# Last attention of a four-layer model: split and stacked per four tiles by DMA, ones matmuls beside its scores, and silu on ACT in the feed-forward before it

### What is the reference?

```python
# layer 2, feed-forward: top 2 of 8 experts by a router, and 2 shared ones, each of 64 hidden
expert = lambda xf, w1, w3, w2: jax.nn.silu(xf @ w1) * (xf @ w3) @ w2
out = einsum('etd,te->td', routed, gates) + shared.sum(axis=0)

# layer 3, attention: 16 heads of 8 features, over x itself and over the context
q, k, v = split_heads(x @ Wqkv + bqkv);  ka, va = split_heads(ctx @ Wqkv_aux + bqkv_aux)
p  = softmax(q k' / sqrt(8));  pa = softmax(q ka' / sqrt(8))
gate = sigmoid(g)                       # one per head
out = (p v) * (1 - gate) + (pa va) * gate
y = out @ Wo + bo
```

### What does the change do?

**Attention.** Queries and keys are projected for four tiles at once into a layout with features on partitions (`tensor_prep3`: kind 0 turns the norm, Q3 and K3 are one 512-column matmul each, V3 four of 128), copied with bias by ACT, and split by GpSimd into three bf16 parts of 128 x 512 (`gpsimd_three_parts`). SyncE writes each part into its places by DMA: slot s of a head is partition s, s+8, s+16, ... of the stack, so a DMA goes from 128 partitions to 16, with 128 runs of 1 KB; a stack of 64 rows per head needs 16 or 13 such DMAs per q or k of a group pair. The context's keys are projected and stacked once, for all tiles. Maxima are split by GpSimd into a 128 x 128 block, turned by one transpose, copied by ACT and put into the stack by one DMA per tile. The value's gate and all biases are folded ahead of time (`vector_prep3`, `tensor_bias3`; `gpsimd_bias3` adds the bias to x). Scores run two tiles ahead of shifted scores. Matmuls of ones (`keep_busy`), whose results nobody reads, stand ahead of each group of shifted scores (256 columns), twice 512 at the fifth chunk, and ahead of the scores before tile 0. ACT instead of VectorE copies the sums. The hardware loop becomes straight code. Groups 0 and 1 and the context are projected during layer 2's feed-forward; groups 2 and 3 and three V3 during the attention. The transfer of f1 waits for the attention's end.

**Feed-forward.** ACT computes silu itself, VectorE has two ops per block (one for the shared), h2 has places for two groups' first blocks, and blocks 0 and 1 of the next group stand before the output matmuls.

```diff
+            spread_gate(0, 1)
             for g in range(4):
-                pe.wait_ge(gT2_done, g + 1)
-                for i in range(1, 5):
-                    n = 5 * g + i
-                    pe.matmul(SETS2[n % 2][2][:, :], pair_sel[:, PAIRS2[i], :], gT2[:, :], start=True, stop=True).then_inc(g2_in_psum, 1)
-                    if i == 4 and g < 3:
-                        turn_gates(g + 1)
-                    if n < 19:
-                        up(n + 1)
-                at_least(pe, x_updated, 5 * B + 4 * g)
+                up(5 * g + 2)
+                if g == 2:
+                    tensor_prep3(pe, 0, V3)
+                for i in range(2, 5):
+                    spread_gate(g, i)
+                    if i < 4:
+                        up(5 * g + i + 1)
+                    if i == 3 and g in (1, 2):
+                        tensor_prep3(pe, g - 1, 0)
+                if g in (1, 2):
...
+                        m = pe.matmul(MISC2[:, j * D:(j + 1) * D], h2[:, slot2(g, i), j * 128:(j + 1) * 128], w2_2[:, PAIRS2[i], :],
+                                      start=(i == 0), stop=(i == 4))
+                m.then_inc(out2_in_psum, 1)
+                if g in (1, 2):
+                    tensor_prep3(pe, g - 1, K3)
 
...
-                    at_least(dve, out2_in_psum, g)
-                    dve.scalar_tensor_tensor(h2[:, p, :], u, 0.5, b[:, :], ALU.mult, ALU.mult).then_inc(h2_done, 1)
+                    dve.tensor_tensor(h, u, b[:, :], ALU.mult).then_inc(h2_done, 1)
                 else:
                     linked(dve, dve.tensor_tensor(u, u, b[:, :], ALU.mult))
                     dve.wait_ge(g2_in_psum, 4 * g + i)
-                    dve.tensor_tensor(h2[:, p, :], u, gate[:, :], ALU.mult).then_inc(h2_done, 1)
+                    dve.tensor_tensor(h, u, gate[:, :], ALU.mult).then_inc(h2_done, 1)
 
             vector_g_stats(dve, 0, 12, 4 * B + 4)
...
-            def tanh(g, i):
+            def silu(g, i):
                 n = 5 * g + i
+                at_least(act, h2_done, n - 1)
                 act.wait_ge(ab2_in_psum, n + 1)
-                act.activation(th2[:, n % 2, :], SETS2[n % 2][0][:, :], ACT.Tanh, scale=0.5).then_inc(tanh2_done, 1)
+                act.activation(th2[:, n % 2, :], SETS2[n % 2][0][:, :], ACT.Silu).then_inc(silu2_done, 1)
 
             for g in range(4):
...
+        def tensor_aux3(pe):
+            pe.wait_ge(late_loaded, LATE_LOADS * 16)
+            pe.wait_ge(g_xnT_done, 12)
+            pe.wait_ge(ahead_step, 7)
+            for n, (psum, lo, hi) in enumerate(KA_PIECES3):
+                pe.matmul(psum[:, 0:hi - lo], wqk3[:, 2, :], ctx_flat[:, lo:hi], start=True, stop=True).then_inc(prep3_in_psum, 1)
+            for n in range(4):
+                pe.wait_ge(prep3_done, n + 1)
+                for j in range(4):
+                    m = pe.matmul(VA_BANK3[n][0:T, j * D:(j + 1) * D], ctxT[:, 4 * n + j, :], wv3[:, 1, :], start=True, stop=True)
+                m.then_inc(prep3_in_psum, 1)
+
...
+            def scores_shifted(b, j):
 
                 half, aux, odd = CHUNKS3[j]
                 p, n = 64 * odd, (T if aux else 128)
-                k = (kaT3 if aux else kT3)[:, u]
-                if j < 2:
-                    at_least(pe, o3_done, b)
-                else:
-                    pe.wait_ge(exp3_done, 8 * b + j - 1)
+                at_least(pe, exp3_done, 8 * b + j - 1)
+                if j == 4:
+                    keep_busy(pe, EXP_RING3[j % 2], 2)
+                keep_busy(pe, EXP_RING3[j % 2], 1, 256)
                 for i in range(4):
                     c = 4 * half + i
-                    m = pe.matmul(EXP_RING3[j % 2][0:n, i * 128:(i + 1) * 128], k[p:p + MAXES3, c, 0:n], qmT3[p:p + MAXES3, c, :],
+                    m = pe.matmul(EXP_RING3[j % 2][0:n, i * 128:(i + 1) * 128], keys3(b, aux, p, ROWS3, c), queries3(b, p, ROWS3, c),
                                   start=True, stop=True)
                 m.then_inc(sT3_in_psum, 1)
 
...
+            def turn_maxima(b):
+
+                pe.wait_ge(maxsplit3_done, b + 1)
+                at_least(pe, x_updated, 6 * B + b - 2 if b >= 2 else 0)
+                pe.transpose(MAXT3, mcol3[:, b % 2, :], ident_b[:, :]).then_inc(mT3_in_psum, 1)
+
+            def turn_back(b):
+
                 pe.wait_ge(ovT3_done, 2 * b + 2)
                 for aux in range(2):
                     for i in range(4):
                         m = pe.transpose(SUMS3[aux][:, i * 128:(i + 1) * 128], ovT3[:, aux, i, :], ident[:, :])
-                m.then_inc(av3_in_psum, 1)
-                if more >= 2:
-                    turn(b + 2, u, 2, (t3_done, t + o + 2))
-            over_tiles(pe, tile, 2)
-            pe.wait_ge(o3_done, B)
-            pe.transpose(T0[1][:, 0:128], o3[:, :], ident[:, :]).then_inc(t3_in_psum, 1)
-            output(B - 1, 5 * B)
+                m.then_inc(back3_in_psum, 1)
+
...
+        def vector_prep3(dve):
+            dve.wait_ge(tanh_done, 3)
+            dve.wait_ge(late_loaded, LATE_LOADS * 16)
+            dve.tensor_scalar(gate3[:, H3:2 * H3 + 1], g3_tanh[:, :], 0.5, 0.5, ALU.mult, ALU.add)
+            linked(dve, dve.tensor_tensor(bvd3[:, :], b3c[:, 4:5], b3c[:, 3:4], ALU.subtract))
+            linked(dve, dve.tensor_scalar(gate3[:, 0:H3], gate3[:, H3:2 * H3], -1.0, 1.0, ALU.mult, ALU.add))
+            w = wv3[:, :, :].rearrange("p a (h d) -> p (a h) d", d=8)
+            dve.tensor_tensor(w, w, gate3[:, 0:2 * H3].unsqueeze(2).to_broadcast([128, 2 * H3, 8]), ALU.mult)
+            dve.scalar_tensor_tensor(bvc3[:, :], bvd3[:, :], gate3[:, 2 * H3:2 * H3 + 1], b3c[:, 3:4], ALU.mult, ALU.add).then_inc(ahead_step, 1)
+            dve.wait_ge(ahead_step, 4)
+            dve.tensor_copy(bias0[:, :], bank[1][0:1, 0:D]).then_inc(ahead_step, 1)
+            dve.wait_ge(ahead_step, 6)
+            dve.tensor_scalar(out_bias3[:, :], bank[1][:, D:2 * D], tg[:, 3:4], None, ALU.mult).then_inc(ahead_step, 1)
+
+        def tensor_bias3(pe):
+            pe.wait_ge(ahead_step, 3)
+            pe.matmul(bank[1][0:1, 0:D], bvc3[:, :], wo3[:, :], start=True, stop=False)
+            pe.matmul(bank[1][0:1, 0:D], ones_row[:, 0:1], bo3[:, :], start=False, stop=True).then_inc(ahead_step, 1)
+            pe.wait_ge(ahead_step, 5)
+            pe.matmul(bank[1][:, D:2 * D], ones_row[:, :], bias0[:, :], start=True, stop=True).then_inc(ahead_step, 1)
+            pe.wait_ge(ahead_step, 7)
+
...
+        def gpsimd_three_parts(pool, x, parts):
+
+            pooled(pool, pool.tensor_copy(parts[0], x))
+            pooled(pool, pool.tensor_tensor(x, x, parts[0], ALU.subtract))
+            pooled(pool, pool.tensor_copy(parts[1], x))
+            return pool.tensor_tensor(parts[2], x, parts[1], ALU.subtract)
...
+        def gpsimd_split3(pool, g, kind):
+            pool.wait_ge(prep3_done, block3(g, kind))
+            if kind == Q3:
+                if g == 0:
+                    pool.wait_ge(aux3_loaded, AUX_LOADS)
+                else:
+                    pool.wait_ge(stack3_loaded[g - 1], STACK_LOADS[g - 1])
+            gpsimd_three_parts(pool, tmp512[:, kind - 1, :], [qkP3[:, kind - 1, i, :] for i in range(3)]).then_inc(pool3_done, 1)
+
+        def gpsimd_bias3(pool, g):
+            x4 = X[:, 4 * g:4 * g + 4, :]
+            pool.wait_ge(g_xn_done, 4 * (12 + g + 1))
+            pool.tensor_tensor(x4, x4, out_bias3[:, :].unsqueeze(1).to_broadcast([128, 4, D]), ALU.add).then_inc(pool3_done, 1)
 
...
+        def sync_stack3(sp, g, kind):
+            dst = (qS3, kS3)[kind - 1][g % 2]
+            if kind == Q3:
+                if g == 1:
+                    sp.wait_ge(x_updated, 6 * B)
+                if g >= 2:
+                    sp.wait_ge(sT3_in_psum, 8 * 4 * (g - 1))
+                sp.dma_start(slot3(dst, MAX3), constant3(0, 512)).then_inc(stack3_loaded[g], 16)
+            elif g < 2:
+                sp.dma_start(slot3(dst, MAX3), constant3(1, 512)).then_inc(stack3_loaded[g], 16)
+            if g < 2:
+                sp.dma_start(slot3(dst, ZERO3), constant3(0, 512)).then_inc(stack3_loaded[g], 16)
+            sp.wait_ge(pool3_done, halves3(g, kind))
+            for part, slots in enumerate((Q_SLOTS3, K_SLOTS3)[kind - 1]):
+                for s_ in slots:
+                    sp.dma_start(slot3(dst, s_), qkP3[:, kind - 1, part, :]).then_inc(stack3_loaded[g], 16)
+
+        def sync_maxrows3(sp, b):
+            sp.wait_ge(mT3_done, b + 1)
+            sp.dma_start(slot3(qS3[b // 4 % 2], MAX3)[:, :, b % 4 * 128:(b % 4 + 1) * 128], mT3[:, b % 2, :]).then_inc(maxrows_loaded[b % 2], 16)
+
...
@@ -2262,7 +2328,8 @@
             if LAST_STAGE >= 2:
                 sync_moe0(sp)
             if LAST_STAGE >= 8:
-                sp.wait_ge(x_updated, 6 * B)
+                sync_attn3(sp)
+                sp.wait_ge(x_updated, 7 * B)
```

842 lines of the change are left out of this document (418 added, 424 removed).

### What did one profiled run look like?

How to read it: one execution, slowest core, us unless ns; L and a number is a source line. 1 busy time by engine, 2 the same in 40 slices (tenths; PEclk the granted TensorE clock), 3 DMA queues, 4 the chain that set the end, 5 groups by cost and what they waited for, 6 DMA issues and landing times.

```text
span 966.5 us, 16047 instructions
## 1 busy us (share of the span) xinstructions
PE 761.1 (79%) x6006; PEld 524.4 (54%) x6007; DVE 537.1 (56%) x1396; ACT 340.0 (35%) x685; POOL 269.7 (28%) x496
## 2 busy tenths in 40 slices
PE   4899999998566938446867985899998889986776
PEld 3566666665415725314553434677776667753664
DVE  2356655655522016597665661667677876636463
ACT  1444344433203310143301111355455654531244
POOL 2132333233160044101030005636354654201030
PEclk8999999999857975576959996576678986755589
DMA  8600000000111310000000002000000000000001
GB/s 258 207 2 0 1 1 1 1 1 1 41 44 46 113 38 22 1 0 1 1 0 1 1 0 88 1 1 3 0 0 0 0 0 1 2 1 1 1 1 45
DMA packets 21076, 22.39 MB, mean 23 GB/s; under 512 B 5286, under 2 KB 18075, under 8 KB 20636
## 3 DMA queue, kind: packets, MB, share of 16 engines
q1 hardware_dynamic: 18698, 19.06, 6.2%
q0 software_dynamic: 1024, 2.10, 0.7%
q10 hardware_dynamic: 1298, 0.47, 0.2%
HBM read 17.43 MB, written 4.19 MB: 22 GB/s over the span
## 4 chain that ended last, share of the span: by engine, by line
PE 39%; DVE 15%; issue 8%; ACT 6%; POOL 3%; another core or an unknown queue 1%; DMA 0%; DVEq 0%; POOLq 0%
PE bank L1723 5%; PE bank L1750 4%; PE bank L1709 3%; PE bank L1822 3%; PE bank L1535 2%; PE bank L1562 2%; PE bank L1735 2%; PE bank L1050 2%; PE bank L2095 2%; PE bank L1040 2%; ACT area_b L1936 2%; DVE mx L1854 1%; ACT area_b L1960 1%; PE bank L1199 1%
## 5 line engine op out<-in xcount | busy, mean ns | idle before, releaser
L1960 ACT ACTIVATE area_b<-bank 128x512 f32<-128x512 f32 (+1 forms) x128 | 72.8, 594 | 51.4 <-PE bank L1750 50.6
L1854 DVE TENSOR_REDUCE mx<-bank 128x4 f32<-128x512 f32 (+1 forms) x128 | 70.1, 579 | 27.3 <-PE bank L1735 26.7
L821 ACT ACTIVATE area_a<-area_a 128x512 f32<-128x512 f32 (+1 forms) x48 | 26.9, 562 | 121.2 <-DVE area_a L735 121.2
L1723 PE MATMUL bank<-area_b,area_a 77*32 77x128 f32 (+1 forms) x1024 | 62.4, 386 | 0.1
L613 PEld LDWEIGHTS bank<-area_a 128*128 128x128 f32 x384 | 46.7, 191 | 24.7 <-issue 24.7
L1750 PE MATMUL bank<-area_b,area_a 54*77 54x128 bf16 (+1 forms) x512 | 56.6, 251 | 4.4 <-ACT area_b L1960 4.1
L909 POOL TENSOR_TENSOR area_a<-area_a,rs 128x512 f32<-128x512 f32 (+1 forms) x48 | 40.9, 881 | 62.9 <-DVE rs L744 62.9
L613 PE MATMUL bank<-area_a 128*128 128x128 f32 x384 | 53.5, 283 | 0.0
L1750 PEld LDWEIGHTS bank<-area_b,area_a 54*77 54x77 bf16 (+1 forms) x512 | 37.0, 121 | 26.8 <-ACT area_b L1960 12.6
L1735 PE MATMUL bank<-area_a,area_b 48*128 48x77 bf16 (+1 forms) x512 | 40.8, 223 | 11.8 <-ACT area_b L1936 10.3
L2013 POOL TENSOR_TENSOR area_b<-qk,zero 128x256 bf16<-128x256 f32 (+1 forms) x32 | 23.0, 718 | 93.3 <-DVE ka L1836 93.3
(11 more groups left out here) (353 smaller groups left out, 1747.1 us busy)
## 6 DMA issues: line engine op xcount, KB each, us to landing
area_b<-in_w SPq DMA_DIRECT2D x16, 256.0 KB, 4.9
f<-in_f SPq DMA_DIRECT2D x1, 2048.0 KB
area_a<-in_f SPq DMA_DIRECT2D x1, 2048.0 KB, 7.9
x_slots<-XN SPq DMA_DIRECT2D x1, 1024.0 KB, 7.1
area_b<-x_slots SPq DMA_DIRECT2D x8, 128.0 KB, 2.3
y_slots<-area_b SPq DMA_DIRECT2D x8, 128.0 KB, 1.8
out<-X SPq DMA_DIRECT2D x1, 1024.0 KB, 4.2
X<-in_x SPq DMA_DIRECT2D x1, 896.0 KB, 11.8
```

What stands on the lines that cost most here:

```text
L1723: m = pe.matmul(SUMS3[aux][32 * j:32 * j + 32, i * 128:(i + 1) * 128], v[:, u, 4 * i + j, :], e[:, 4 * i + j, :], start=True, stop=True)
L1854: dve.tensor_reduce(mx3[:, aux, heads3(half, odd)], SCORES_RING3[j % 2][:, 0:4 * n].rearrange("p (h k) -> p h k", k=n), AX.X, ALU.max, neg ...
L1960: act.activation((ea3 if aux else em3)[:, heads3(half, odd), :], EXP_RING3[j % 2][0:n, :].rearrange("p (h q) -> p h q", q=128), ACT.Exp, s ...
```

### How fast was the old version?

| | |
|---|---|
| median of 3 runs | 965.6 us |
| the profiled execution, its own time | 968.4 us |
| its span, first to last instruction | 966.5 us |
| TensorE busy | 761.1 us, 79% |
| VectorE, ACT, GpSimd busy | 537.1, 340.0, 269.7 us |
| mean granted TensorE clock | 0.802 |

### What did the forecast say?

It took each attention tile as a chain with no engine full, TensorE bounding at the low clock. Terms -89.2, +3.5 and +1.6 made -84.1: 884.3 us for the profiled execution, 2.8 less for the median, 882; range 864 to 932.

### Faster or slower?

Change in run time: -7.2%.

The changed kernel takes 898.2 us (median of four runs, 892.7 to 906.5), the kernel before 964.3 (median of four, 962.5 to 970.1). The ratio is 0.9285, 95% interval 0.9231 to 0.9339. The profiled execution took 892.67 us (span 890.9, mean granted clock 0.864) against 968.43 (966.5, 0.802): 75.8 saved where the sum had 84.1.

A forecast was written before the change was run, and what follows sets the result against it.

The forecast's parts named there:

- The tile: Last attention: 11.0 us a tile, from 10.2 of TensorE work plus 0.8 for waits; bounds 9.8 and 13.85.
- Prologue and end: Last attention: 13 us before the loop, at the pace of the maxima, and 5.5 us for the end.
- The attention as a whole: Last attention: 196.5 us instead of 285.7, so -89.2.
- GpSimd at tiles 4 and 8: Last attention: GpSimd's splits delay the next tile's maxima, up to 1.5 us twice; 2 us in all, nothing to 6.
- a sign of being wrong: Last attention: a jump at tiles 4 and 8 of over 3 us would show the prediction wrong.
- The chain ahead of the experts: Bias and gates ahead of the experts' feed-forward: new small steps lie on the path, +3.5 us (2.5 to 5).
- To the second feed-forward: From the experts' first transpose to the second feed-forward's first up-projections: 0 in the sum.
- Context ahead of the gates: Second feed-forward: context work fills TensorE's hole before the gates are turned; gates at 517.1, +3.6 us.
- The feed-forward's loop: Second feed-forward: projections +5.7, idle recovered -6, full clock -1.7; with the gates' +3.6, together +1.6 us.
- the 1.7 for a full clock behind the gates: Second feed-forward: TensorE no longer idles 3.5 us, after which four rows took 3.65 instead of 1.98: -1.7 us.
- Stacking by DMA and f1: Stack DMAs during feed-forward and attention, and f1's transfer moved to the attention's end: both cost nothing.
- The clock: Rival in the last attention: clock stays mixed, 3.1 us more a tile, 932 us in all; chance 0.20.

The follow-up runs named there:

- the second experiment: GpSimd's three-way split of the context's keys starts only once the second feed-forward's gates are final, against the changed kernel: 893.5 us, ratio 0.9248.
- the halved DMAs: Each stack DMA cut into two of half the columns, against the changed kernel: 897.6 us, ratio 0.9271.
- tanh: Tanh and one more VectorE pass per block in place of silu, against the changed kernel: 908.6 us, ratio 0.9408.
- the late block: Second block of the next group again behind layer two of a group, not ahead of it, against the changed kernel: 904.3 us, ratio 0.9294.

### Why was the prediction right, and where it was not?

- **The tile** (11.0 us): 10.60 plain, 11.1 and 12.6 with projections in them, 12.3 over all sixteen with the prologue and the end in (196.9/16). Adding TensorE's start-to-start times gave 10.2, or 9.8 without the projections' share, against 10.30 busy in a plain tile; the 0.8 for waits was 0.3. Right in mechanism, and in size because the two misses cancel. (The low bound of 9.8 was worked out wrong: 24 groups at 0.03 less make 9.5. Neither the point nor the range uses it.)
- **Prologue and end:** the first exponential starts 15.8 us behind the start of the feed-forward's last update, 15.0 behind its end, not 13; the scores of two tiles go at TensorE's pace with its ones, not at the maxima's. The end takes 6.1, not 5.5.
- **The attention as a whole** (-89.2): -88.8, and that half a microsecond is luck. Against the sum the prologue has +2.0, the end +0.6 and GpSimd's two tiles +4.1, and the sixteen tiles without that (169.6 us instead of 176) give 6.4 back.
- **GpSimd at tiles 4 and 8** (2 us, "nothing to 6"): 6.1 in the profiled run (12.43 and 16.83 against 11.58 each without it), and up to 23 in the traces of others. Tile 8's 5.2 is the jump of over 3 us that I had named as a sign of being wrong. I looked for late maxima, a wait for GpSimd's result. The maxima were in time. What GpSimd did was hold up VectorE's own instruction, and TensorE's wait for that was followed by the half clock, in 10 of the 12 such tiles of six traces and in none of the same tiles without the wait. The step named the right place and the wrong mechanism.
- **The chain ahead of the experts** (+3.5): 4.09 from clip_sig to the transpose instead of 0.25, so +3.84. Right. The stretch is still 1.0 shorter because of the late copies in the profile of before, 5.0 us that belong to that execution. So 5.0 of the 75.8 saved aren't the change's.
- **To the second feed-forward** (0 in the sum): +6.1. This is the sum's first failed step: I gave GpSimd's new memsets no line at all. 4.3 are the memsets over the norm: moving all five gives 4.4 back at the next step, and the long one alone, put into the kernel before, costs 3.0. The rest, about 1.5, lies in layer two's keys and values, which ran slower at the low clock (22.4 us from the hidden maximum to the values before, 23.8 after, 22.6 to 23.2 with the memset moved); it goes with the shift in time, and more isn't shown.
- **Context ahead of the gates** (+3.6): TensorE's part came out as summed (free at 522.4), but the gates turned 8.9 later. The failed sentence is that the hole would be closed by TensorE's work alone; GpSimd's split of that same context, four instructions of 1.2 and 2.5 us, had no cost in my sum because GpSimd was idle there. The experiment returns 4.5 of the 5.3 too much.
- **The feed-forward's loop** (-2.0 from the gates on): -0.4. The failed step is the 1.7 for a full clock behind the gates. It rested on a TensorE that no longer idles there; it idled 5.16, and the first group took 20.59 at a clock of 0.81 instead of 18.37 at 1.00 with the split late. Those 2.2 are more than the 1.6 missing; the last group went the other way, with its 40 output matmuls in 4.73 us where the kernel before took 6.32. Of the 6 us to be recovered, silu's freed pass is 1.6 and the late one of the two blocks ahead 1.0; no run divides the rest.
- **Stacking by DMA and f1** (0): right. A stack DMA landed 2.4 us behind its issue where my row had 1.8, TensorE waited for none, and the last stretch takes 95.1 us against 95.8.
- **The clock** (mixed, 0.20): full in 15 tiles of the profiled run, 0.70 in tile 8. The half-clock stretches that came weren't those of the rival but followed on short waits. They differ between executions (the second experiment's four runs have mean clocks of 0.836 to 0.865), and the median of the changed kernel lies 5.5 above its profiled run; that the same waits are behind these 5.5 is likely by the five other traces, and not shown. Of the 16.2 between forecast and median, 8.4 are the table's (892.7 against the sum's 884.3), these 5.5 come on top, and 2.3 are the step that I took from the sum down to the median.

### What carries over to other kernels?

An idle GpSimd isn't free: each of its instructions is an amount of time for which VectorE's SBUF-only instructions can stand still, and where two follow each other it can stand through both (3.52 and 0.96 us here), so put long ones where VectorE works from PSUM or waits, and cost them at their own length where they meet a chain. Look in the trace for instructions that take the length of a neighbour instead of their own. And a wait of 1 us on a TensorE that otherwise never rests is to be priced with the half-clock stretch that may follow, here 5 to 15 us; take the wait away first, and only then count how many ones products are needed. When a trace is compared with another to price an edit, compare the granted clock of each stretch first: twice here (tanh, the late block) 1 to 2 us of clock lay over what the edit cost.

### What did the runs show of the hardware that I had not expected?

- The busy share of the profile doesn't tell the level of the clock: a tile with TensorE busy 13.66 us of 14.03 stayed at 0.50, one with 9.91 of 10.20 stayed at 1.00.
- One wait of 1.14 to 1.20 us was followed by nothing (tile 4 of the profiled run, tile 1 with the halved DMAs), by some 10 us (tile 8) or by nearly two tiles (tile 4 with the memset moved) at the half clock, in kernels that are alike from there on.
- A step made faster in one stage can come with a slower whole: 4.9 us earlier into the attention, 15.8 us longer in it. Whether the one brought the other isn't shown.
